# A graph attention layer with its MLP: five hardware loops of the projection stage written out as straight code

## What was changed

The five loops (one on each engine) become Python loops that emit each group's instructions one after the other. The order of the work, the buffers and the waits stay; semaphore targets and load addresses become constants. TensorE and VectorE emit 16 groups where they had the code of 8, ScalarE 16 for 4, GpSimd 16 for 2, and SyncE 16 loads for 8.

```diff
@@ SyncE @@
-            with sp.Fori(1, NB // RX) as gi:
-                for par in range(RX):
-                    g = gi * RX + par
-                    sp.wait_ge(xin_free, g + (1 - RX))
-                    sp.dma_start(xin[par], x[bass.ds(g, 1)].rearrange("g p t n -> (g p) t n")
-                                 ).then_inc(xin_in[par], 16)
+            for g in range(RX, NB):
+                sp.wait_ge(xin_free, g + 1 - RX)
+                sp.dma_start(xin[g % RX], x[g]).then_inc(xin_in[g % RX], 16)
@@ GpSimd @@
-            with pool.Fori(0, NB // 2) as gi:
-                for par in range(2):
-                    pool.wait_ge(var1, gi * 2 + (par + 1))
-                    pool.tensor_tensor(rstd_2[:, par, :], var_eps[:, :], minus_half[:, :], ALU.pow
-                                       ).then_inc(rstd1, 1)
+            for g in range(NB):
+                pool.wait_ge(var1, g + 1)
+                pool.tensor_tensor(rstd_2[:, g % 2, :], var_eps[:, :], minus_half[:, :], ALU.pow
+                                   ).then_inc(rstd1, 1)
@@ ScalarE @@
-            for g in range(2):
-                project_act(g, g)
-            with act.Fori(1, NB // 2) as gi:
-                for par in range(2):
-                    project_act(gi * 2 + par, par)
+            for g in range(NB):
+                project_act(g, g % 2)
@@ VectorE @@
-            with dve.Fori(0, NB // RX - 1) as gi:
-                for par in range(RX):
-                    g = gi * RX + par
-                    group_stats(g + 1, gi + (par + 1) // RX, (par + 1) % RX)
-                    group_rows(g, par)
-                    group_variance(g + 1, (par + 1) % RX)
-            for g in range(NB - RX, NB):
+            for g in range(NB):
@@ TensorE @@
-            with pe.Fori(0, NB // RX - 1) as gi:
-                for par in range(RX):
-                    project(gi * RX + par, par)
-            for g in range(NB - RX, NB):
+            for g in range(NB):
                 project(g, g % RX)
```

## What the kernel has to compute

```python
def layernorm(x, g, b, eps=1e-5):
    m = mean(x, -1, keepdims=True)
    v = var(x, -1, keepdims=True)
    return (x - m) / sqrt(v + eps) * g + b

def ref(x, adj, W, a, ...):              # x 8192x512, adj 8192x8192 int32, W 512x64
    h = layernorm(x, ln1_g, ln1_b)
    Wh = h @ W
    e = (Wh @ a[:64])[:, None] + (Wh @ a[64:])[None, :]
    e = where(e >= 0, e, 0.2 * e)
    att = softmax(where(adj > 0, e, -9e15), axis=1)
    x = x + (att @ Wh) @ fc_w.T + fc_b
    h2 = layernorm(x, ln2_g, ln2_b)
    m = gelu(h2 @ fc1_w.T + fc1_b)       # hidden size 1024
    return x + m @ fc2_w.T + fc2_b
```

## Where the time went without the edit

| | |
|---|---|
| Median of 3 runs | 1812.93 us (1811.88 to 1818.19) |
| Profiled execution, its own time | 1811.12 us |
| Profiled execution, its span | 1809.3 us |
| TensorE busy in the span | 1672.7 us (92%) |
| VectorE busy | 1588.0 us (88%) |
| ScalarE busy | 1297.7 us (72%) |
| GpSimd busy | 455.9 us (25%) |
| Mean granted TensorE clock | 0.975 |
| Instructions | 28066 |
| Projection stage, first product to last | 20.88 to 111.89 us of the span |

### One profiled run, no edit

How to read it: one execution, slowest core, us unless ns; L and a number is a source line. 1 busy time by engine, 2 the same in 40 slices (tenths; PEclk the granted TensorE clock), 3 DMA queues, 4 the chain that set the end, 5 groups by cost and what they waited for, 6 DMA issues and landing times.

```text
span 1809.3 us, 28066 instructions
## 1 busy us (share of the span) xinstructions
PE 1672.7 (92%) x10254; PEld 1232.8 (68%) x10286; DVE 1588.0 (88%) x2405; ACT 1297.7 (72%) x1733; POOL 455.9 (25%) x414
## 2 busy tenths in 40 slices
PE   6976679999999999999999999999999999999998
PEld 5873336766776767677667767676776677676777
DVE  7869899999989899999999999999999999989931
ACT  3546578777877777777778777777777787777822
POOL 1130102222223232222212222322232222322222
PEclk9977689999999999999999999999999999999999
DMA  5515666565556656565666556565656555555510
GB/s 201 196 56 199 216 205 215 182 225 186 192 189 193 208 194 215 182 224 178 224 188 199 192 175 213 192 216 182 226 177 226 188 191 192 199 197 198 181 47 24
DMA packets 96105, 338.53 MB, mean 187 GB/s; under 512 B 11747, under 2 KB 12067, under 8 KB 93926
## 3 DMA queue, kind: packets, MB, share of 16 engines
q1 hardware_dynamic: 95974, 336.82, 55.7%
HBM read 319.90 MB, written 16.88 MB: 186 GB/s over the span
## 4 chain that ended last, share of the span: by engine, by line
PE 46%; DVE 34%; issue 11%; POOL 4%; ACT 3%; DMA 1%; SPq 0%; DVEq 0%; ACTq 0%; PEldq 0%; POOLq 0%
PE bank L969 14%; DVE arena L704 13%; DVE arena L716 10%; PE bank L953 8%; PE bank L897 6%; PE bank L898 6%; PE bank L907 4%; PE bank L850 3%; POOL rstd L441 2%; DVE stats L766 2%; POOL m_lo L446 2%; DVE arena L763 2%; PE bank L836 1%; ACT mneg L524 1%; PE bank L942 1%
## 5 line engine op out<-in xcount | busy, mean ns | idle before, releaser
L716 DVE SCALAR_TENSOR_TENSOR arena<-arena 128x1024 bf16<-128x1024 int32 x512 | 690.0, 1348 | 27.7 <-DMA arena<-in_adj_tiles 9.1
L523 ACT ACTIVATE mpos<-arena 128x1024 fp32r<-128x1024 bf16 x512 | 542.6, 1060 | 232.3 <-DVE arena L716 228.1
L524 ACT ACTIVATE mneg<-arena 128x1024 fp32r<-128x1024 bf16 x512 | 536.3, 1048 | 0.0
L704 DVE TENSOR_SCALAR arena<-arena,negd 128x512 bf16<-128x512 f32 x1024 | 512.7, 542 | 22.1 <-ACT mneg L524 19.1
L897 PE MATMUL bank<-mpos,wpos 128*128 128x512 f32 x1024 | 449.1, 439 | 67.0 <-ACT mneg L524 38.5
L446 POOL TENSOR_TENSOR m_lo<-arena,m_hi 128x256 fp32r<-128x256 f32 x256 | 216.1, 849 | 835.7 <-ACT m_hi L533 835.7
L898 PE MATMUL bank<-mneg,wneg 128*128 128x512 f32 x1024 | 411.0, 401 | 0.0
L897 PEld LDWEIGHTS bank<-mpos,wpos 128*128 128x128 f32 x1024 | 197.6, 193 | 158.4 <-ACT mneg L524 76.5
L531 ACT ACTIVATE arena<-bank,fc_bias 128x256 f32<-128x256 f32 x256 | 118.8, 464 | 185.5 <-PE bank L953 140.7
L969 PE MATMUL bank<-fc_hi,m_hi 128*128 128x512 f32 x512 | 224.6, 439 | 27.3 <-POOL m_lo L446 26.3
L898 PEld LDWEIGHTS bank<-mneg,wneg 128*128 128x128 f32 x1024 | 198.9, 194 | 42.7 <-issue 11.1
(11 more groups left out here) (113 smaller groups left out, 1693.6 us busy)
## 6 DMA issues: line engine op xcount, KB each, us to landing
arena<-in_adj_tiles SPq DMA_DIRECT2D x512, 512.0 KB, 3.9
xin<-in_x SPq DMA_DIRECT2D x16, 1024.0 KB, 4.8
arena<-in_x SPq DMA_DIRECT2D x32, 512.0 KB, 4.9
out<-arena SPq DMA_DIRECT2D x32, 512.0 KB, 5.4
arena<-sac_dram SPq DMA_DIRECT2D x49, 256.0 KB, 8.2
arena<-in_fc_wt SPq DMA_DIRECT2D x2, 2048.0 KB, 9.9
fcw<-in_fc_wt SPq DMA_DIRECT2D x2, 128.0 KB, 3.1
arena<-in_fc_b SPq DMA_DIRECT2D x1, 256.0 KB, 4.4
```

The lines of the kernel that those rows point to most:

```text
L523: act.activation(mpos[:, q % RM, :], src, ACT.Relu, scale=2.0).then_inc(masks, 1)
L524: act.activation(mneg[:, q % RM, :], src, ACT.Relu, scale=-2.0).then_inc(masks, 1)
L704: ins = dve.tensor_scalar(sign_ring[:, q % RS, u * BLK:(u + 1) * BLK], s_bc[:, par, :], negd[:, j:j + 1], 0.5, ALU.is_ge, ALU.subtract)
L716: dve.scalar_tensor_tensor(out=sign_ring[:, q % RS, :], in0=adj_ring[:, q % RA, :], scalar=0.0, in1=sign_ring[:, q % RS, :], op0=ALU.is_gt ...
```

## Timing with the edit

The edit hardly moved the run time (-0.32%).

| | before | after |
|---|---|---|
| Median | 1811.53 us (12 executions, 1808.3 to 1821.38) | 1806.71 us (12 executions, 1803.88 to 1811.93) |
| Profiled execution | 1811.12 us, span 1809.3 us | 1805.39 us, span 1803.6 us |
| Instructions | 28066 | 27760 |

The ratio of after to before is 0.9968, with a 95% interval of 0.9953 to 0.9982: 5.8 us less (3.3 to 8.5 us), and 4.8 us less by the medians. The forecast of "within 0.5%" held. The forecast time did not: 1806.71 us lies just under the range, and the gain is more than twice the 2.1 us of the sum.

What follows compares the result with a forecast made beforehand. TensorE was taken to bound the kernel where the change acts; twelve groups at 68.08 us in place of 70.22 us save 2.1 us, so 1812.9 - 2.1 = 1810.8 us, with a range of 1807.0 to 1815.5 us.

Steps and rivals of the forecast that it cites:

- within 0.5%: Whole kernel: time changes by at most 0.5% either way, chance 0.92; faster or slower by more, 0.04 each.
- the range: Whole kernel: 1807.0 to 1815.5 us around 1810.8 us, since the runs before lie up to 6 us apart.
- The sum of 2.1 us for the groups: Projection: twelve looped groups fall from 70.22 us to 68.08 us at the straight groups' 5.67 us each, 2.1 us less.
- The other engines' loops, taken as hidden behind TensorE: Loops of the engines other than TensorE: their cost is hidden behind TensorE, so no term was added for them.
- The attention stage, put at nothing: Attention stage: it starts only once the projection is complete, so the 2.1 us should reach the end, with no other term.
- Full clock from the first product on: Projection: from 20.88 us to 108.12 us TensorE is busy over nine tenths of every stretch at full clock.
- The rival that code which runs once has to be fetched, at 0.8 us a group: Twelve new straight groups: each waits 0.8 us for instructions, giving about 1822 us; slower by over 0.5% had chance 0.04.

## Afterwards

### Why the direction was right and the gain came out more than twice the forecast

**The main cause.** TensorE's hardware loop was the largest cost that the change took away. With it alone written out the kernel's ratio to before was 0.9975 (0.9953 to 0.9997), and a projection group took 5.67 us in place of 5.77 us within a loop pass and 6.18 us at its start. With only the other four loops written out the ratio was 1.0003 (0.9976 to 1.0029), and the groups stayed as they were. From the first group's first product to the last group's, the straight code is 2.0 to 2.1 us shorter where the clock was up from the start (87.25 and 85.22 us in the projection stage alone, with 101 extra products keeping TensorE busy ahead of it; 87.24 and 85.15 us in the whole kernels with the same), and from the second group on it is 2.0 us shorter in the kernels of the change themselves (81.5 and 79.5 us). TensorE also idles 0.2 us less ahead of the first product (0.3 us in every profile with its loop written out, 0.5 us or more in every one with it). That is 2.3 us of the measured 4.8 us in the medians. The other half arose in the attention stage, whose code the change does not touch.

**The sum of 2.1 us for the groups.** The prediction took twelve groups at the pace of the three that were straight already. Right: four groups take 22.69 us after, 5.67 us each, exactly that pace. It missed the 0.2 us ahead of the first group.

**The other engines' loops, taken as hidden behind TensorE.** Right for the projection: the groups keep their 5.77 us with the other four written out. Not right for the kernel: writing them out moved idle times of VectorE in the attention stage, as follows.

**The attention stage, put at nothing.** This step failed. The prediction let the 2.1 us "reach the end" and had no term for a change in the stage behind the projection. The stage, from VectorE's first adjacency instruction to the end, took 1679.04 us before and 1673.42 us after in the profiled executions, and three things lie in that.

- A part follows the code. In the three profiles with the loops of SyncE, GpSimd, ScalarE and VectorE written out, the tenth block took 99.1 us, the twelfth 98.9 us and the end 105.0 to 105.1 us. In the four with ScalarE's, VectorE's and SyncE's loops kept, the figures were 99.7 to 101.2 us, 99.1 us and 105.4 us. Sum: 0.6 + 0.3 + 0.35, about 1.2 us. Behind it stand single idle times of VectorE that lie at other places in the stage: ahead of one instruction of the tenth block 0.58 us in all four against 0.21 us in all three, ahead of one near the end 0.53 us against 0.14 us, and ahead of one of the twelfth block 0.28 us in all three and none in the four. In the twelfth the idle VectorE let GpSimd's square root finish in 0.55 us in place of 1.51 us; how that makes the block shorter is not shown further. What makes VectorE stand idle there is not shown, nor by a run which of the three engines' loops moves it.
- A part is the clock. In the tenth block TensorE waits for GpSimd (1.8 us before, 1.7 us after); in two of the four profiles with loops kept, and in none of the three without, its granted clock fell to 0.50 behind that wait, which cost 1.5 us more. A third one of the four had such a fall in the fourteenth block. Seven profiles are few for whether that follows the code.
- A part is chance. In the first block the clock changes between its two levels six to ten times, and that block took 92.8, 94.6, 95.8 and 98.0 us with the three loops kept and 94.2, 95.5 and 95.9 us without: no order by the code. The second block took 90.4 us in one profile of each kind and 91.2 to 91.3 us in the others. The 2.5 us that the pair of profiles shows in these two are not shown to be the change's.

Together: 2.3 us in the projection, 1.2 us by the code in the attention stage, and up to 1.5 us more where the clock does not fall, so 3.5 to 5.0 us. The measured 4.8 us lie in it. All seven profiles agree with that: from the third block to the end the stage took 1490.1 to 1492.6 us in the four with the three loops kept and 1488.0 to 1489.9 us in the three without, 2.6 us less in the mean. That the parts add up to the measured gain is a reckoning; the first is shown by runs, the second by profiles that agree with each other, the third only by single cases. The executions' times by themselves would not show the second term: with TensorE kept busy ahead of it, the projection alone gained 2.9 us (2.4 to 3.4) and the whole kernel 4.3 us (2.8 to 5.8), and the two intervals overlap.

**Full clock from the first product on.** This was read from one execution and is not a property of the kernel. In seven profiles, of whole kernels and of ones cut behind the projection, the clock rose at 20, 25, 26, 39, 49, 52 and 52 us. At the lower level a group takes 10.6 us in place of 5.8 us, so an execution loses up to 14 us in the projection. The Trainium skill (TensorE: Matmul & The Clock Gate, Part 1: The HAM clock gate) says that "the default state is throttled, and activity releases the throttle", and warns that the same kernel differs from run to run and that one should not fit to one cold count. The trace agrees that the clock starts low (0.23 us for each of the first transposes, 0.11 us later) and that executions differ (118.87 to 133.05 us for one and the same kernel cut behind the projection, 127.4 to 128.15 us once TensorE was busy ahead of it). Activity alone did not bring the rise soon: with the other four loops written out, TensorE at the lower clock was 96% busy for 31 us before it. This also means that between the two profiled executions the projection seems to have gained 0.1 us where it was otherwise 2.4 us ahead: the later rise took 2.3 us back in the first group. Whether straight code brings the rise earlier on the average stays open: the means of the kernels cut behind the projection differ by 5.0 us without the extra products, with an interval of -1.2 to 11.1 us.

**The rival that code which runs once has to be fetched, at 0.8 us a group.** It did not show: the groups of the kernel after took 5.67 to 5.70 us each once the clock was up, with 0.3 us at most of waiting ahead of its first product. Its price was also off by the saving, since 1810.8 us and twelve times 0.8 us are 1820.4 us and not about 1822 us.

**The range.** It was drawn from the three times of before, 6 us apart. It allowed for the spread of before and not for a second term in the gain. The measured median lies 0.3 us under its lower bound and 4.1 us under the forecast. Of these, 1.4 us come from the base: the forecast started from 1812.9 us, the median of three executions, and over twelve it was 1811.53 us. The other 2.7 us are gain that the sum did not have.

### What to carry to other kernels

A small loop cost on the bounding engine is read well from groups that are straight already in the same stage: compare the step from group to group and multiply. Where stages have idle gaps of TensorE, compare block by block over several profiles before putting a difference of one pair down to the change: here the clock moved 2.3 us one way in the first group and 1.5 us the other way in the tenth block. In this kernel the stage whose code was untouched ran about 1.2 us of 1675 us shorter, because an engine's short idle times fell elsewhere; an allowance of about a microsecond for such a stage would have been right here. To find such idle times, set the same instructions of two traces side by side, and look at what stood idle ahead of them and not only at how long they took.

### What the runs showed of the hardware that I had not expected

- TensorE 96% busy at the lower clock for 31 us, three groups long, without a rise; once risen, the clock stayed up through groups that were 92% busy (21.57 of 23.24 us).
- GpSimd's square root of 128x1 elements took 1.5 us in 60 of 64 cases of the kernel before, and 0.55 us in the last four, where VectorE was idle. In the three profiles without the three loops the 42nd took 0.55 us as well: there VectorE began its instruction 0.2 us behind it, in the other four 0.15 us ahead of it.
- Idle times of VectorE of 0.58 us (0.23 us elsewhere) and 0.28 us (none elsewhere) came ahead of one and the same instruction in every profile of a kind and moved when the code of the stage before changed.
- The twelfth block, of 99 us, repeats to 0.03 us among kernels of a kind (99.11 to 99.14 us, 98.85 to 98.88 us), so pieces of 0.3 us of 1800 us can be told from profiles while the executions' times, 10 us and more apart, cannot tell them.
